# A transformer block: the low halves of the FFN's middle tiles, from GpSimd to VectorE

## What was changed

The subtraction has the same operands, the same semaphore and the same waits, and is issued by VectorE. GpSimd's queue loses it. On VectorE it stands one step behind: `hl` of step j-1 is made right before `hidden` of step j, and that of step 10 after the loop.

```diff
-                def low(g, j):
-                    pool.wait_ge(hh_ready, g * KI + j + 1)
-                    wait(pool, down_done, g * G)
-                    pool.tensor_tensor(hl[:, j, :], h[:, j % 2, :], hh[:, j, :], ALU.subtract).then_inc(hl_ready, 1)
-
...
                     for step in range(KI):
-                        if live(f):
-                            low(f, step)
                         if step in (5, 7) and live(s):
                             gather(s, (step - 5) // 2)
...
+                def hidden_low(g, j):
+                    dve.wait_ge(hh_ready, g * KI + j + 1)
+                    wait(dve, down_done, g * G)
+                    dve.tensor_tensor(hl[:, j, :], h[:, j % 2, :], hh[:, j, :], ALU.subtract).then_inc(hl_ready, 1)
+
...
                         if live(f):
+                            if step:
+                                hidden_low(f, step - 1)
                             hidden(f, step)
...
+                    if live(f):
+                        hidden_low(f, KI - 1)
                     if live(w):
                         add(w, 3)
                         norm_x(w)
```

## The program it belongs to

```python
def _L0_ffn_ref(x, gate_up_packed, gate_up_scales, down_packed, down_scales):
    w_gu = _dequant_fp4(gate_up_packed, gate_up_scales, GROUP_SIZE)   # [2*1408, 512]
    w_down = _dequant_fp4(down_packed, down_scales, GROUP_SIZE)       # [512, 1408]
    gate_up = jnp.einsum('bsh,oh->bso', x, w_gu)
    gate, up = (gate_up[..., :I], gate_up[..., I:])
    h = jax.nn.silu(gate) * up
    y = jnp.einsum('bsi,hi->bsh', h, w_down)
    rms = jnp.sqrt(jnp.mean(y * y, axis=-1, keepdims=True) + EPS)
    return y / rms
...
x = x + _L0_attn_ref(_layernorm(x), ...)        # mixture of experts and a shared expert
x = x + _L0_xattn_ref(16, 256, 512, ..., _layernorm(x), ctx_2048)   # WKV recurrence over time
x = x + _L0_ffn_ref(_layernorm(x), ...)
```

## Where the time went without the edit

| | before |
|---|---|
| median of the runs | 1307.11 us |
| the profiled execution: its time, and its span | 1309.12 us, 1307.3 us |
| TensorE busy, matmuls | 955.0 us (73%) |
| VectorE busy | 814.8 us (62%) |
| ScalarE busy | 723.5 us (55%) |
| GpSimd busy | 366.1 us (28%) |
| `hl` on GpSimd, L1119 | 88 times, 118.8 us, mean 1350 ns |
| `h` on VectorE, L1229 | 88 times, 65.9 us, mean 749 ns |
| the chain that ended last | TensorE 37%, ScalarE 16%, VectorE 11%, GpSimd 1% |

### One profiled run, no edit

The page is one execution under the profiler, slowest core; times in us unless marked ns, Lnnn a source line. Parts: engine busy times, 40 slices in busy tenths (PEclk is TensorE's granted clock), DMA queues, the critical chain, the costliest instruction groups (busy, mean ns, idle before and its releaser), DMA issues.

```text
span 1307.3 us, 13732 instructions
## 1 busy us (share of the span) xinstructions
PE 955.0 (73%) x4540; PEld 466.9 (36%) x4540; DVE 814.8 (62%) x1400; ACT 723.5 (55%) x1093; POOL 366.1 (28%) x323
## 2 busy tenths in 40 slices
PE   7901013555142288998998999799799899999997
PEld 3301001333011143443444444344344444444443
DVE  7576036778267967857866876776776676664111
ACT  3463435776346567648647746674864763673220
POOL 1044774541022023322321331232132133221120
PEclk9955556777566588999999899899899989999999
DMA  9232242432512010030002002002000100100000
GB/s 339 109 50 98 101 138 69 129 122 85 181 48 65 16 41 14 27 99 25 7 25 73 1 17 79 3 1 82 17 1 25 41 1 17 49 1 17 17 1 33
DMA packets 46150, 73.93 MB, mean 57 GB/s; under 512 B 13765, under 2 KB 14917, under 8 KB 46080
## 3 DMA queue, kind: packets, MB, share of 16 engines
q1 hardware_dynamic: 38272, 60.41, 13.9%
q0 software_dynamic: 7808, 12.65, 3.6%
HBM read 68.78 MB, written 14.73 MB: 64 GB/s over the span
## 4 chain that ended last, share of the span: by engine, by line
PE 37%; ACT 16%; DVE 11%; issue 8%; POOL 1%; DMA 0%; SPq 0%; ACTq 0%; DVEq 0%; POOLq 0%
PE psum L1610 6%; PE psum L1608 6%; PE psum L1609 6%; PE psum L1592 5%; PE psum L1593 5%; PE psum L1595 4%; ACT L1435 3%; DVE hidden L1229 3%; ACT silu L1435 2%; PE psum L1550 2%; ACT L1421 2%; PE psum L1628 2%; ACT inverse L1421 2%; ACT inverse L1423 2%; PE psum L1648 2%
## 5 line engine op out<-in xcount | busy, mean ns | idle before, releaser
L1592 PE MATMUL psum<-xh,w_gu_h 128*128 128x512 f16 x704 | 273.3, 388 | 23.5 <-DVE hidden L1229 20.4
L1593 PE MATMUL psum<-xlo,w_gu_h 128*128 128x512 f16 x704 | 272.6, 387 | 0.0
L1119 POOL TENSOR_TENSOR hidden_l<-hidden,hidden_h 128x512 f16<-128x512 f32 x88 | 118.8, 1350 | 403.9 <-ACT hidden_h L1439 403.9
L1595 PE MATMUL psum<-xh,w_gu_l 128*128 128x512 f16 x704 | 181.3, 380 | 0.0
L1229 DVE SCALAR_TENSOR_TENSOR hidden<-psum,kd,silu 128x512 f32<-128x512 f32 x88 | 65.9, 749 | 145.1 <-ACT silu L1435 145.0
L1609 PE MATMUL psum<-w_d,hidden_h 128*128 128x512 bf16 x352 | 133.4, 379 | 0.0
L1608 PE MATMUL psum<-w_d,hidden_h 128*128 128x512 f16 x352 | 133.4, 379 | 0.0
L1610 PE MATMUL psum<-w_d,hidden_l 128*128 128x512 f16 x352 | 133.4, 379 | 0.0
L1592 PEld LDWEIGHTS psum<-xh,w_gu_h 128*128 128x128 f16 x704 | 70.2, 100 | 110.6 <-DVE hidden L1229 24.1
L1439 ACT ACTIVATE hidden_h<-hidden 128x512 f16<-128x512 f32 x88 | 55.4, 630 | 97.8 <-DVE hidden L1229 97.8
L1435 ACT ACTIVATE silu<-psum,kd 128x512 f32<-128x512 f32 x88 | 60.2, 684 | 72.2 <-PE psum L1595 71.7
(11 more groups left out here) (280 smaller groups left out, 1880.7 us busy)
## 6 DMA issues: line engine op xcount, KB each, us to landing
arena<-in_x SPq DMA_DIRECT2D x8, 1024.0 KB, 13.3
x_ring<-in_x SPq DMA_DIRECT2D x8, 1024.0 KB, 5.6
vT<-in_ctx SPq DMA_DIRECT2D x32, 256.0 KB, 2.8
out<-hidden SPq DMA_DIRECT2D x32, 256.0 KB, 2.0
set_raw<-in_Wg SPq DMA_DIRECT2D x6, 1024.0 KB, 6.6
slot_rows<-arena SPq DMA_DIRECT2D x8, 768.0 KB, 3.9
set_raw<-in_Wd SPq DMA_DIRECT2D x6, 512.0 KB, 7.5
w_d<-in_Wg SPq DMA_DIRECT2D x2, 1024.0 KB, 9.0
```

Of the source, the lines that this page charges most:

```text
L1119: pool.tensor_tensor(hl[:, j, :], h[:, j % 2, :], hh[:, j, :], ALU.subtract).then_inc(hl_ready, 1)
L1592: pe.matmul(bank(2 * b + n), p.w_gu_h[:, k, a], xh[:, k, :], start=(k == 0), stop=False)
L1593: pe.matmul(bank(2 * b + n), p.w_gu_h[:, k, a], xlo[:, k, :], start=False, stop=False)
L1595: mm = pe.matmul(bank(2 * b + n), p.w_gu_l[:, k, a], xh[:, k, :], start=False, stop=(k == KH - 1))
```

## Expected

TensorE was taken as close to full, losing time to a ScalarE-VectorE chain. Per round 2.0 us less and 0.5 us more gave 1.5 us, 10.5 us over seven rounds: 1297 us, range 1285 to 1308.

## Measured

Run time went up by 0.54%.

The changed kernel took 1314.09 us (median of 9 runs, 1312.86 to 1317.21); the kernel before 1307.11 us (also the median of 9 runs, 1305.47 to 1311.25). The ratio is 1.0054, with a 95% interval of 1.0039 to 1.0069: slower, by half a per cent. The profiled execution took 1313.21 us, with a span of 1311.5 us (before 1307.3 us).

The account below looks back on a forecast made before the run.

Parts of the forecast that it names:

- VectorE was held while GpSimd subtracted, and the change ends that: On VectorE: a fill took 0.74 us alone and 1.75 us beside GpSimd's subtraction, read as a 1.0 us hold each time.
- The two fills give 1.0 us each, 2.0 us a round, on the chain to the exponential: One fill in step 1 and one in step 2, ahead of ScalarE's logarithm: 2.0 us less per round on that chain.
- In later steps gain and cost about cancel: In steps after 1 and 2, time freed from holds and time added by subtractions should about cancel.
- In step 1 0.5 us are added: Ahead of step 1's `hidden`: a subtraction of an estimated 0.7 us meets only 0.21 us free, so 0.5 us are added.
- The end of the round has the down projection to hide in: The subtraction of step 10, which waits for its `hh`, was to be hidden by the down projection.
- The counter-case: Where `hidden` is already late, subtractions delay it 0.7 us in two steps of seven rounds: 1317 us; slower had chance 0.09.

## Review

### Why the prediction was wrong

The forecast was 10 us faster, and the kernel became 7 us slower (1307.11 to 1314.09 us, ratio 1.0054). The main cause is the place of the new subtraction in VectorE's queue: it stands right before `hidden`, and in steps 1 and 6 and at the end of a round VectorE came to `hidden` late already. There some 0.3, 0.6 and 0.2 us a round were added, 7.55 us in all by the starts of `hidden`, and only 3.96 us came back from the hold. A round was forecast to gain 2.0 us and to lose 0.5 us; over the seven it gained 0.57 us and lost 1.08 us in the mean. With only the subtraction of step 5 moved ahead of a wait, and the work unchanged, the kernel took 1308.91 us, ratio 0.9999 to the kernel before. With three copies of the subtraction put into the kernel before at steps 1, 6 and 10 it took 1316.76 us (1.0073); with the same three copies at steps 3, 5 and 8, where VectorE waits for silu, 1308.16 us (1.0004).

Point by point:

- *VectorE was held while GpSimd subtracted, and the change ends that.* Right. In the stage before, 56 VectorE instructions took 0.8 us or more longer than the shortest of their form, 50.0 us in all; after the change none of these forms is above its usual length, and with GpSimd's subtraction cut to 4 of its 512 columns none takes over 0.04 us more than the shortest of its form. The fill of `exp_k_v` had a longest duration of 1755 ns, and has one of 751 ns.

- *The two fills give 1.0 us each, 2.0 us a round, on the chain to the exponential.* This is the step that failed in the gain. The held fill was priced by its own length, where what counts is how long the next engine waited for it. ScalarE loads the table of its logarithm (1.28 us) meanwhile, and waited only 0.51 us. It also did not happen in each round: of the fourteen fills of steps 1 and 2, ScalarE waited for six, and for two of step 7. One view of the kernel before, the waits of ScalarE over the stage, holds the whole sum:

```profile
ACT inverse L1421 <- DVE exp_k_v L1194: 4.1, 8, 0.5
```

  Eight waits and 4.1 us, against the 14 us counted. With GpSimd's subtraction cut to 4 columns, so that nothing is held and nothing is added, the kernel was 0.21% faster (0.06 to 0.37%), and its steps other than 4 to 5 were 4.04 us shorter in sum.

- *In later steps gain and cost about cancel.* This is the step that failed in the cost. The sum of VectorE's work does about cancel (60.1 us in, 50.0 us out), but the two do not meet. In step 5 the time given back falls ahead of a wait for TensorE, which only grows (1.83 to 2.84 us); the subtraction falls behind that wait, ahead of the `hidden` of step 6, which has no slack, and is paid in seven rounds, 4.00 us. ScalarE's rounding, its tables and the next silu follow that `hidden`, so the delay stays.

- *In step 1 0.5 us are added.* Right in kind, but 0.29 us in six rounds and 0.58 us in the seventh: 2.30 us in all.

- *The end of the round has the down projection to hide in.* Nearly. The last subtraction, with its wait for `hh`, shows in the starts of `hidden` in one round only, the sixth, which has no shared expert left to start: it is 0.23 us longer in all four traces with the last subtraction on VectorE and in none of the others. In the five rounds that start a shared expert it is the subtraction of step 9 that counts. It delays the `hidden` of step 10, and ScalarE's rounding of the next shared expert's input stands behind it: 3.35 us later than before in one round, where TensorE's part before it is 2.98 us later. That fits the 0.2 us lost in each such round; with the subtraction moved behind that `hidden`, four of the five took as long as before (50.4 us from step 8 to the next step 0), and the fifth 0.35 us more.

- *The counter-case, delays of 0.7 us in two steps of seven rounds with no stall taken back, 1317 us,* named the mechanism and the direction. Its 9.8 us of delays measured 6.30 us in steps 1 and 6, with 1.25 us more at the end of the rounds, and the hold did give 4 us back. As these starts explain only half of the 7 us, that 1314 us lies so near to it is in part luck.

Left open: of the 7 us, the starts of `hidden` outside step 4 to 5 explain 3.6. In the two traces of the changed kernel the step from 4 to 5 accounts for another 1.0 and 1.6 us, and no row shows the rest. That step follows TensorE's wait for the exponential. In one round of the kernel before TensorE stood idle for 4.38 us up to 614.56 us, and the granted clock was at its lower level, 1.2 GHz (0.50), from 616.40 to 617.40 us and back at 2.4 GHz (1.00) from 618.40 us on. Four stretches of 4.6 us from the `hidden` of step 4 on, in two rounds of the kernel before and the same two of the changed one; the columns are the busy times (and instructions) of TensorE, its weight loads, VectorE, ScalarE and GpSimd, then the mean granted clock as a share of 2.4 GHz, the DMA share and GB/s. Before:

```profile
616.40:621.00 4.60, 4.60 (x20) 1.97 (x19) 4.55 (x7) 3.74 (x5) 1.39 (x1) 0.86 0.01 4
723.70:728.30 4.60, 4.60 (x16) 1.75 (x15) 4.54 (x7) 3.74 (x5) 1.38 (x1) 0.65 0.00 0
```

Changed:

```profile
617.10:621.70 4.60, 4.60 (x15) 1.78 (x14) 4.51 (x8) 3.73 (x5) 0.00 (x0) 0.62 0.00 0
726.10:730.70 4.60, 4.60 (x15) 1.66 (x14) 4.55 (x8) 3.73 (x5) 0.00 (x0) 0.60 0.00 0
```

Where the clock came back to full speed early (0.86), the step took 7.07 us, where it did not, 8.0 to 8.3 us. The first six rounds of all eight traces agree: at a mean of 0.82 to 0.89 over such a stretch the step took 6.98 to 7.23 us, at 0.75 to 0.78 7.34 to 7.62 us, at 0.55 to 0.69 7.88 to 8.52 us. The kernel before has one early round among its first six, the changed kernel none in either trace, and the kernels with three subtractions moved and with GpSimd's cut to 4 columns have three each. The delays of steps 1 and 6 and of the round's end do not bring this about by themselves: with the three copies at steps 1, 6 and 10, which delay the same `hidden`, step 4 to 5 took 53.77 us over the seven rounds, and 54.50 us in the kernel before. Whether the change causes it in another way, or the executions merely differ, was not settled; nor does one trace of each kernel fix the last microseconds, as the stages ahead of the FFN alone differ by 4 us between two executions of one kernel.

### What to carry to other kernels

Price a slowed instruction by what the next engine waited for it, from the list of waits, and not by its own excess: here 50 us of held VectorE were 4 us of path. When work moves onto an engine with an in-order queue, mark that engine's waits: what was put behind a wait and ahead of a late result was paid, and the same work put ahead of the wait cost nothing that these runs show. Moving three of the eleven subtractions, one ahead of such a wait and two behind the late result, turned 0.54% slower into 0.34% faster than the kernel before.

### What the runs showed of the hardware

When VectorE and GpSimd meet, either can be the one that is held, and the starts in the profile do not tell which. In one round of the kernel before a fill of `exp_k_v` starts at 929.60 us and GpSimd's subtraction 0.04 us behind it; the fill took 1.75 us and GpSimd 1.15 us. In another round the two also start 0.04 us apart, in the same order, and here the fill kept its length, GpSimd took 1.71 instead of 1.15 us, and the next VectorE instruction was held in its place (timeline of all engines):

```profile
497.25 0.75 DVE L1194 SCALAR_TENSOR_TENSOR exp_k_v<-exp_k_v,bonus,sum_v 128x510 f32<-128x510 f32 x1
...
497.29 1.71 POOL L1119 TENSOR_TENSOR hidden_l<-hidden,hidden_h 128x512 f16<-128x512 f32 x1 [5.80 <-ACT hidden_h L1439]
...
498.03 1.52 DVE L1201 TENSOR_TENSOR yt<-exp_k_v,inverse 128x510 f32<-128x510 f32 x1
```

In that round the step from 2 to 3 took 7.51 us, as without any hold; in a round where the fill was held it took 8.01 us. The Trainium skill, "SBUF — State Buffer", section "Who interferes with whom", states that a VectorE instruction with two inputs in SBUF contends with a GpSimd instruction that reads SBUF, that the lock is exclusive, and that issue order decides who blocks. The traces agree on who contends: the held instructions are of five forms, all with two SBUF tensors as inputs, and the time added to one was 0.8 to 1.0 us. Which of the two was issued first no run here shows.
